# State-space scan: the product with C moves to GpSimd, the sum over states to TensorE, the input product is issued one state ahead

### Which function is being tuned?

```python
dA = jnp.exp(dt_A)                       # (4, 1024, 128, 16)
dB = dt[..., None] * B_param[:, :, None, :]
def step(h, inp):
    dAt, dBt, xt, Ct = inp
    h = dAt * h + dBt * xt[..., None]
    h_norm = jnp.sqrt(jnp.sum(h * h, axis=(1, 2), keepdims=True))
    scale = jnp.minimum(20.0 / (h_norm + 1e-08), 1.0)
    h = h * scale
    y = jnp.einsum('bdn,bn->bd', h, Ct) + Dp * xt
    return (h, y)
```

### Which lines change?

The product with C goes to GpSimd, which reads a copy of C's banks that ScalarE makes in SBUF. GpSimd's add to y is gone: TensorE adds the product into PSUM banks 6 and 7 by f32 matmuls with the identity, two source matmuls a state, and ScalarE copies the sum to y once a sequence. VectorE's input product of state n+1 now stands ahead of the scan of state n.

```diff
+                    def sum_y(n):
+                        if n == 0:
+                            pe.wait_ge(y_added, b)
+                        pe.wait_ge(hc_done, N_ST * b + n + 1)
+                        for c in range(CPB):
+                            ins = pe.matmul(psum[:, 6 + c, :], ident[:, :], hc[:, n % 2, c * CH:(c + 1) * CH],
+                                            start=n == 0, stop=n == N_ST - 1)
+                        ins.then_inc(hc_used, 1)
                     for n in range(N_ST):
                         pe.wait_ge(u_done, N_ST * b + n)
...
                         ins.then_inc(bb_full, 1)
-                        pe.wait_ge(hc_done, N_ST * b + n)
+                        pe.wait_ge(c_copied, N_ST * b + n)
...
                         ins.then_inc(cb_full, 1)
+                        if n >= 2:
+                            sum_y(n - 2)
                         if n:
                             norm(n - 1)
+                    sum_y(N_ST - 2)
                     norm(N_ST - 1)
+                    sum_y(N_ST - 1)
...
                         act.activation(d_a[:, n % 2, :], d_a[:, n % 2, :], ACT.Exp, scale=16.0).then_inc(da_ready, 1)
+                        act.wait_ge(cb_full, N_ST * b + n + 1)
+                        act.wait_ge(hc_done, N_ST * b + max(n - 1, 0))
+                        act.activation(c_sb[:, n % 2, :].rearrange("p (c t) -> p c t", c=CPB), psum[:, 2:4, :], ACT.Copy)\
+                           .then_inc(c_copied, 1)
                         if n:
                             squares(n - 1)
                     squares(N_ST - 1)
+                    act.wait_ge(hc_used, N_ST * (b + 1))
+                    act.activation(seq(y_t, b).rearrange("p (c t) -> p c t", c=CPB), psum[:, 6:8, :], ACT.Copy)\
+                       .then_inc(y_added, 1)
...
+                def inputs(b, n):
+                    i = N_ST * b + n
+                    dve.wait_ge(bb_full, i + 1)
+                    if n >= 2:
+                        dve.wait_ge(scan_done, i - 1)
+                    dve.tensor_tensor(two(u_in[:, n % 2, :]), psum[:, 0:2, :], two(seq(dtx, b)), ALU.mult)\
+                       .then_inc(u_done, 1)
...
+                    inputs(b, 0)
                     for n in range(N_ST):
                         i = N_ST * b + n
-                        dve.wait_ge(bb_full, i + 1)
-                        dve.tensor_tensor(two(u_in[:, n % 2, :]), psum[:, 0:2, :], two(seq(dtx, b)), ALU.mult)\
-                           .then_inc(u_done, 1)
+                        if n + 1 < N_ST:
+                            inputs(b, n + 1)
...
                         dve.wait_ge(sq_ready, N_ST * b + max(n - 1, 0))
+                        dve.wait_ge(hc_done, N_ST * b + max(n - 1, 0))
                         dve.tensor_tensor_scan(h_st[:, n % 2, :], d_a[:, n % 2, :], u_in[:, n % 2, :], 0.0,
                                                ALU.mult, ALU.add).then_inc(scan_done, 1)
-                        dve.wait_ge(scan_done, i + 1)
-                        dve.wait_ge(cb_full, i + 1)
-                        dve.wait_ge(y_added, N_ST * b + max(n - 1, 0))
-                        dve.tensor_tensor(two(hc[:, n % 2, :]), psum[:, 2:4, :], two(h_st[:, n % 2, :]), ALU.mult)\
-                           .then_inc(hc_done, 1)
...
             def pool_scan(pool):
...
+                        pool.wait_ge(c_copied, i + 1)
+                        pool.wait_ge(scan_done, i + 1)
+                        pool.wait_ge(hc_used, N_ST * b + max(n - 1, 0))
                         settled(pool)
...
+                        pool.tensor_tensor(hc[:, n % 2, :], c_sb[:, n % 2, :], h_st[:, n % 2, :], ALU.mult)\
+                            .then_inc(hc_done, 1)
```

More of the change, by code:

```diff
@@ L1019, in macaron_kernel @@
         d_a, u_in, h_st, hc = (q_words[:, i * 2048:(i + 1) * 2048].rearrange("p (i t) -> p i t", i=2) for i in range(4))
+        c_sb = k_words[:, 3072:5120].rearrange("p (i t) -> p i t", i=2)
         a_neg, a16 = small[:, 10:12, :], small[:, 12:14, :]
@@ L1028, in ssm @@
             sm = (var_ready, stats_ready, h_ready, ht_full, ht_ready)
[L1029 to L1032, removed]
+            (bb_full, cb_full, u_done, da_ready, scan_done, sq_ready, sq_used, c_copied, hc_done, hc_used, y_added, norm_read,
+             flag_ready, s_link, t_link, y_ready, yt_full, yt_read, b_copied, u_pool) = signals(
+                tag, "bb_full cb_full u_done da_ready scan_done sq_ready sq_used c_copied hc_done hc_used y_added "
+                "norm_read flag_ready s_link t_link y_ready yt_full yt_read b_copied u_pool")
             wdt, wbc, a_log = wq[:, 0, :], wk[:, 0, 0:2 * N_ST], wk[:, 1, 0:N_ST]
@@ L1177, in act_scan @@
                     squares(N_ST - 1)
+                    act.wait_ge(hc_used, N_ST * (b + 1))
+                    act.activation(seq(y_t, b).rearrange("p (c t) -> p c t", c=CPB), psum[:, 6:8, :], ACT.Copy)\
+                       .then_inc(y_added, 1)
             def dve_scan(dve):
+                two = lambda a: a.rearrange("p (c t) -> p c t", c=CPB)
+                def inputs(b, n):
[5 more added lines that the diff above has]
+                       .then_inc(u_done, 1)
                 dve.wait_ge(dt_done, 2 * B)
                 with dve.Fori(0, B) as b:
+                    inputs(b, 0)
                     for n in range(N_ST):
                         i = N_ST * b + n
-                        two = lambda a: a.rearrange("p (c t) -> p c t", c=CPB)
-                        dve.wait_ge(bb_full, i + 1)
-                        dve.tensor_tensor(two(u_in[:, n % 2, :]), psum[:, 0:2, :], two(seq(dtx, b)), ALU.mult)\
-                           .then_inc(u_done, 1)
+                        if n + 1 < N_ST:
+                            inputs(b, n + 1)
                         dve.wait_ge(u_done, i + 1)
@@ L1190, in dve_scan @@
                         dve.wait_ge(sq_ready, N_ST * b + max(n - 1, 0))
+                        dve.wait_ge(hc_done, N_ST * b + max(n - 1, 0))
                         dve.tensor_tensor_scan(h_st[:, n % 2, :], d_a[:, n % 2, :], u_in[:, n % 2, :], 0.0,
                                                ALU.mult, ALU.add).then_inc(scan_done, 1)
-                        dve.wait_ge(scan_done, i + 1)
-                        dve.wait_ge(cb_full, i + 1)
-                        dve.wait_ge(y_added, N_ST * b + max(n - 1, 0))
-                        dve.tensor_tensor(two(hc[:, n % 2, :]), psum[:, 2:4, :], two(h_st[:, n % 2, :]), ALU.mult)\
-                           .then_inc(hc_done, 1)
+                    dve.wait_ge(scan_done, N_ST * (b + 1))
                     dve.wait_ge(sq_used, N_ST * (b + 1))
@@ L1209, in pool_scan @@
                     for n in range(N_ST):
-                        pool.wait_ge(hc_done, N_ST * b + n + 1)
+                        i = N_ST * b + n
+                        pool.wait_ge(c_copied, i + 1)
+                        pool.wait_ge(scan_done, i + 1)
+                        pool.wait_ge(hc_used, N_ST * b + max(n - 1, 0))
                         settled(pool)
[L1212 to L1218, removed]
+                        pool.tensor_tensor(hc[:, n % 2, :], c_sb[:, n % 2, :], h_st[:, n % 2, :], ALU.mult)\
+                            .then_inc(hc_done, 1)
             def dve_end(dve):
-                dve.wait_ge(y_added, N_ST * B)
+                dve.wait_ge(y_added, B)
                 with dve.Fori(0, B) as b:
```

### What does the profiler show before the change?

How to read it: one execution, slowest core, us unless ns; L and a number is a source line. 1 busy time by engine, 2 the same in 40 slices (tenths; PEclk the granted TensorE clock), 3 DMA queues, 4 the chain that set the end, 5 groups by cost and what they waited for, 6 DMA issues and landing times.

```text
span 3848.9 us, 54876 instructions
## 1 busy us (share of the span) xinstructions
PE 3139.2 (82%) x17528; PEld 1323.2 (34%) x17528; DVE 2664.3 (69%) x5187; ACT 1682.5 (44%) x2192; POOL 381.5 (10%) x327
## 2 busy tenths in 40 slices
PE   4599999899974444465999998999748999999996
PEld 1133444366641000121444343666521222222224
DVE  7677777255547999886777772555578887878843
ACT  1045555633215555310555555332101666666673
POOL 5100000000001333350000000000040000000001
PEclk8589999999986555575999998999865999999997
DMA  3300110000000000022010000000060011111000
GB/s 86 88 17 17 25 25 17 1 1 0 0 10 0 0 0 0 16 57 78 17 25 25 17 17 1 1 0 1 6 148 19 20 25 30 30 28 30 18 5 26
DMA packets 63563, 89.03 MB, mean 23 GB/s; under 512 B 11240, under 2 KB 38376, under 8 KB 62568
## 3 DMA queue, kind: packets, MB, share of 16 engines
q1 hardware_dynamic: 63320, 85.86, 9.0%
HBM read 59.87 MB, written 22.54 MB: 21 GB/s over the span
## 4 chain that ended last, share of the span: by engine, by line
PE 61%; DVE 22%; issue 9%; POOL 3%; ACT 2%; SPq 1%; DMA 1%; DVEq 0%; POOLq 0%; ACTq 0%
PE psum L394 15%; PE psum L461 13%; PE psum L732 11%; PE psum L488 9%; DVE q_stack L1191 6%; PE psum L721 6%; DVE m_max L526 5%; DVE m_max L528 4%; DVE q_stack L1186 2%; ACT e_t L619 2%; PE psum L397 1%; PE psum L492 1%; PE psum L202 1%; PE psum L427 1%; PE psum L903 1%
## 5 line engine op out<-in xcount | busy, mean ns | idle before, releaser
L619 ACT ACTIVATE e_t<-psum 128x1024 f32<-128x1024 f32 (+3 forms) x1280 | 1105.0, 897 | 711.6 <-PE psum L488 383.2
L394 PE MATMUL psum<-k_stack,q_stack 96*128 96x512 bf16 (+3 forms) x2560 | 883.3, 379 | 181.5 <-DMA k_stack<-k_dram 69.5
L526 DVE TENSOR_REDUCE m_max<-psum 128x1 f32<-128x512 f32 (+3 forms) x1536 | 792.7, 554 | 317.4 <-PE psum L394 173.5
L528 DVE TENSOR_REDUCE m_max<-psum 128x4 f32<-128x512 f32 x1024 | 650.0, 686 | 154.8 <-PE psum L394 147.6
L488 PE MATMUL psum<-q_stack,k_stack 120*128 120x512 bf16 (+4 forms) x2560 | 719.2, 352 | 32.3 <-issue 22.9
L461 PE MATMUL psum<-e_t,v_unit 128*9 128x512 f32 (+3 forms) x5120 | 594.0, 535 | 1.1 <-ACT e_t L619 0.7
L394 PEld LDWEIGHTS psum<-k_stack,q_stack 96*128 96x128 bf16 x2560 | 224.7, 98 | 1019.6 <-DVE m_max L528 450.2
L732 PE MATMUL psum<-h_t,k_stack 128*128 128x512 f32 x1024 | 466.9, 600 | 8.5 <-DVE e_t L820 8.5
L820 DVE TENSOR_TENSOR e_t<-e_t,psum 128x512 f32<-128x512 f32 x256 | 175.4, 688 | 289.6 <-ACT e_t L861 288.1
L861 ACT ACTIVATE e_t<-psum 128x512 f32<-128x512 f32 x256 | 152.0, 597 | 498.5 <-PE psum L732 498.4
L488 PEld LDWEIGHTS psum<-q_stack,k_stack 97*128 97x128 bf16 (+1 forms) x2560 | 242.7, 99 | 235.3 <-ACT e_t L619 72.4
(11 more groups left out here) (164 smaller groups left out, 2497.8 us busy)
## 6 DMA issues: line engine op xcount, KB each, us to landing
q_stack<-q_dram SPq DMA_DIRECT2D x144, 192.0 KB
q_dram<-q_parts SPq DMA_DIRECT2D x120, 128.0 KB, 2.3
k_stack<-k_dram SPq DMA_DIRECT2D x48, 192.0 KB
k_stack<-k_dram SPq DMA_DIRECT2D x96, 48.0 KB
k_stack<-in_w SPq DMA_DIRECT2D x2, 2048.0 KB, 14.5
k_dram<-k_parts SPq DMA_DIRECT2D x24, 128.0 KB
q_stack<-m_t SPq DMA_DIRECT2D x64, 48.0 KB
q_stack<-in_zero_rows SPq DMA_DIRECT2D x3, 768.0 KB
```

The costliest lines, as they stand in the source:

```text
L394: ins = pe.matmul(psum[:, n % 2, 0:w], q_stack[0:SROWS, head, qt * P:(qt + 1) * P], k_stack[0:SROWS, g if causal else head, c * CH:c * CH ...
L526: ins = dve.tensor_reduce(m_max[:, qt, s, c:c + 1], psum[:, n % 2, 0:w], AX.X, ALU.max)
L528: ins = dve.tensor_reduce(m_max[:, qt, s, 4 * c:4 * c + 4], psum[:, n % 2, :].rearrange("p (j k) -> p j k", k=P), AX.X, ALU.max)
L619: act.activation(e_t[:, k % 2, 2 * p:2 * p + 2, off:CH], psum[:, 3 + 2 * p:5 + 2 * p, off:CH], ACT.Exp).then_inc(e_ready, 1)
```

### How fast was the old version?

| what | value |
|---|---|
| time, median of 3 | 3850.11 us (3842.79 to 3851.54) |
| span of the profiled execution | 3848.9 us |
| stretch of the 64 states | about 1216 to 1605 us |
| scan L1191 | 64 times, mean 3450 ns, least 2292, most 3626 |
| product with C L1196 | 64 times, mean 1224 ns |
| input product L1186 | 64 times, mean 1214 ns |
| GpSimd add L1217 | 60 times, mean 2353 ns |
| ScalarE tanh, exp, square | means 1133, 1057, 1056 ns |
| pairs of matmuls for B, C (L1146, L1151) | 1.03 us a pair |
| VectorE busy, 1312 to 1412 us | 97.83 of 100 us |
| ScalarE and TensorE busy, same stretch | 50.44 and 48.28 us |
| granted TensorE clock, same stretch | 0.50 of full speed |
| the same, 1646 to 1706 us, TensorE busy 13.58, 14.50 and 12.68 of each 20 us | 0.76, 0.75, 0.77 |
| VectorE L1191 and L1186 in the chain that ended last, whole kernel | 6% and 2% |

### Did it help?

New time over old: 1.0038, so close to no change.

The changed kernel took 3864.63 us (median of 5, 3859.26 to 3869.14), the kernel before 3849.81 us beside it: ratio 1.0038, 95% interval 1.0025 to 1.005. It is slower by 0.4%. The profiled execution has a span of 3862.9 us, 14.0 more than before.

The account below looks back on a forecast made before the run. VectorE bounds the 64 states at 6.03 us each. After: 60 x 5.7 + three changes of 10.3 + start 7 = 380 us against 388; 391 with a sixth at half clock, perhaps 2 back; likeliest 3855 us, range 3837 to 3905.

Parts of the forecast that it names:

- a ring that takes back what VectorE gains: Scan stage: square, norm, B matmuls, input product and scan run without overlap, where VectorE's work alone would leave 3.5 us.
- VectorE bounds the kernel, and scans return to 2.29 us: Scan stage before: VectorE's 6.03 us a state bounds; without GpSimd's add running into it, each scan falls from 3.60 to 2.29.
- The product ahead closes a ring of 5.7 us at full clock and 6.65 at half: Scan end to scan end, through square, norm, B matmuls, input product: about 5.7 us at full clock, 6.65 at half.
- The clock rises with the f32 sums, a sixth of the time at half, 11 us of the sum: TensorE: added sums raise the clock from 0.50, with fallbacks; about a sixth at half clock turns 380 us into 391.
- 60 steps of a sequence, all at the ring's 5.7 us: Steps within the sequences: 60 x 5.7 us at full clock, or 60 x 6.65 at half.
- A sequence change takes 10.3 us at full clock, 13.2 at half: Three sequence changes, each the last state's sum, then two input products before the first scan: 10.3 us, 13.2 at half.
- 380 to 391 us for the stage against 388, less 2 for the transposes: Scan stage: 380 us at full clock, 391 with about a sixth at half, against 388 before; transposes may win 2 back.
- A sum costs 1.7 us a state at full clock: TensorE's f32 sum over states: 4 x 0.43 = 1.7 us a state at full clock, 3.5 at half.
- Transposes behind the scan win 2 us back: Transposes following the scan stage: may win back 2 us.
- The way to the other side, 3840 us with the clock full throughout: Strongest way to a faster kernel: TensorE's clock stays full throughout and the kernel takes 3840 us.

### Why was the prediction right in direction and short by 10 us?

The forecast was 3855 us, range 3837 to 3905, with a chance of 0.48 for slower, 0.27 for a time within 0.2% and 0.25 for faster; 3864.6 was measured. The direction held and the size fell short by 10 us. The mechanism, a ring that takes back what VectorE gains, was forecast and came. That the sum came so close is in part luck: two of its errors, of some 14 us each, cancelled.

**The main cause.** The change took about 153 us of work off VectorE in the scan stage (two steps: the product with C moved away, and each scan fell from 3.60 to 2.28 us because GpSimd no longer ran into it), and VectorE then waited 152.4 us for the B matmuls. The reason is the input product issued one state ahead. It needs the result of B matmuls that TensorE issues behind the norm of the scan that has only just ended, so square, norm, B, input product and scan form a ring with no overlap, 5.73 us a round at TensorE's full clock. With the input product put back in its place and all else of the change kept, the kernel took 3779.33 us, 85 us less than the changed one and 1.8% less than the kernel before. With the input product left ahead, but the B matmuls issued ahead of the norm, it took 3786.55 us. Both runs show 4.67 us a state, against 6.04 before the change and 5.89 on average in the rounds of the changed kernel.

**What tipped the balance to slower.** The ring as such ran at the pace of the kernel before: the 52 rounds behind the first of each sequence gained 2.5 us in all. The turn from one sequence to the next decided the sign. The last step of each sequence, two scans back to back, took 2.2 us instead of 6.0, 15.4 us less in all four. But the three changes took 14.9, 15.4 and 14.3 us between the scans instead of 8.3, 19.7 us more, and the four first steps 7.0 to 7.8 us instead of 4.7, 11.6 us more. With TensorE's and ScalarE's work reordered at the sequence ends only, and the ring kept, the kernel took 3843.38 us, 0.9987 of the kernel before (0.9977 to 0.9996). A reordering that moved the wait into the next sequence's first state took 3860.12 us.

Point by point:

- *VectorE bounds the kernel, and scans return to 2.29 us.* Right: 97.83 of 100 us busy before, and scans of 2.28 after.
- *The product ahead closes a ring of 5.7 us at full clock and 6.65 at half.* Right: 5.73 us in the changed kernel's rounds at full clock; with the sums' matmuls cut to 8 columns, and so a clock near half, 6.57.
- *The clock rises with the f32 sums, a sixth of the time at half, 11 us of the sum.* Right: 0.50 became 0.79 to 0.86. The 52 rounds behind the first step of each sequence took 306.4 us, 5.89 each, 10.0 us more than 52 of the 5.7 that the forecast gave them at full clock.
- *60 steps of a sequence, all at the ring's 5.7 us.* Wrong at both ends. The last step of each sequence has no input product and took 2.2 us: the four were counted 14.1 us too high. The four first steps took 30.4 us, 7.6 more than counted, since in the three behind a change ScalarE, held by the copy of y, squares the first scan late, and TensorE is at the half clock there.
- *A sequence change takes 10.3 us at full clock, 13.2 at half.* Too low: 14.9 on average, 13.7 us more in all three than counted at full clock. The term counted one sum ahead of two input products. In the trace the last two scans run back to back, GpSimd's two products take 6.45 us because the first is held up by the last scan, both last sums stand behind them, and a sum (two matmuls, four records in the trace) takes 3.78 us at the half clock instead of 1.98. This and the last steps are one event, read on its two sides, and their errors cancelled by luck. From the first scan to the last the sum came to 384 us, and 390.1 were measured; the 7.6 us of the first steps account for the difference.
- *380 to 391 us for the stage against 388, less 2 for the transposes.* The sum gives 3 us more than before, less 2, or about 3851 us; no term stands for the other 4 us of the 3855. It also put 7 us ahead of the first scan and nothing behind the start of the last, where the 388 of before hold 11.3 us beside the 376.7 from first to last scan. In the changed kernel the first scan started 1.3 us later than before.
- *A sum costs 1.7 us a state at full clock.* Nearly: its four records took 1.98 us with their tail.
- *Transposes behind the scan win 2 us back.* Wrong. The first set took 1.11 us instead of 1.98, but the other three took 1.98 again, and the last norm waits behind a sum. The chain that ended last in the changed kernel (start us, us, what) shows the way to the end of the stage:

```profile
1613.68 2.29 DVE q_stack L1220
...
1616.13 4.16 POOL q_stack L1240
1620.34 3.78 PE psum L1148 x4
1624.12 0.96 PE psum L1140 x2
...
1625.27 1.22 DVE small L1224
```

  From the last scan's start to the next stage is 29.8 us, 2.8 more than before. Later stages gave 3.5 us back, which no run here explains; the five executions of the changed kernel lie up to 9.9 us apart.

- *The way to the other side, 3840 us with the clock full throughout.* It did not come, as the clock did not stay full, and no run shows what a full clock alone would give. With all 52 rounds at 5.73 us they would take 298.0 us by an estimate from these durations, 8.4 less, which falls short of the 24.6 us from 3864.6 to 3840. A freer order brought more: 3779 us.

### What carries over to other kernels?

Before an operation is issued a round ahead, follow its producers back through each engine's own program order. If one stands behind work that waits for the current round's result, the move ahead closes a ring, and relief of the bounding engine turns into waiting: here 153 us of work became 152 us of wait. Count the rounds where an outer loop turns over one by one: the last round, the change and the first round each had another length than the rounds between. And a wait that is only reordered may come up again one step later.

### What did the runs show of the hardware?

GpSimd and VectorE hold each other up, nearly whole instructions at a time, when VectorE runs the scan, whose inputs both lie in SBUF. A scan of 2.28 us took 3.43 to 3.60 when a 2.35 us GpSimd operation was under way at its start: in the kernel before, the add ended at 1410.12 and the scan 2.14 us later. When the scan was first, GpSimd's product took 4.16 us instead of 2.35. The input product, with one input in PSUM, took 1.22 us beside the same GpSimd operation. The Trainium skill's page "SBUF — State Buffer", section "SBUF: two separate sides", calls the port pair of the two engines an exclusive lock, held for the whole instruction, that an operation of VectorE with two SBUF inputs takes as well, against a GpSimd operation that reads SBUF. The trace agrees, in both directions.

More work on TensorE made the ring faster. With the f32 sums the granted clock was 0.79 to 0.86 and a pair of bf16 matmuls of 512 columns took mostly 0.59 us; with 8-column sums the clock was 0.52 to 0.57 and the pair took 1.01, and the kernel took 3892.5 us instead of 3864.6. The clock also fell back within a steady rhythm: in the changed kernel the sum that began at 1404.52 took 1.98 us, the one a round later, at 1410.25, took 3.62, with the same matmuls in both rounds and TensorE idle for 1.67 and 2.31 us ahead of them. The Trainium skill's page "TensorE: Matmul & The Clock Gate", section "What's actually happening", gives TensorE two clocks, 1.2 and 2.4 GHz; the trace agrees, as most pairs took 0.59 or 1.01 us, and the few between, such as 0.67 us at 1409.78 ahead of the sum of 3.62, stand where the level changed. The means between 0.50 and 1.00 are then mixtures of the two.
